# Second attention: the mixing of a group in two slots, V and VR in other slots, the chunks written out, and VectorE's last slot carried into the next chunk

## The chip, the cores and the metric

One Trainium2 chip, one core. TensorE (PE) does the matrix products and the transposes, VectorE (DVE), ScalarE (ACT) and GpSimd (POOL) the rest, SyncE (SP) issues most transfers. The metric is the device time in microseconds (us).

## The reference, cut to what matters

The program is a small network of four layers on x of 4 x 512 tokens x 128: an attention to a context of 154 rows, a mixture of 16 experts, a second attention to the same context, and a second mixture of 8 experts. The change lies in the third layer, the second attention:

```python
def _L1_xattn_ref(x, y, Wq, bq, Wk, bk, Wv, bv, W1, b1, W2, b2):
    ...                                   # 16 heads of 8 columns, B = 4, N = 512, M = 154
    q = (x @ Wq + bq).reshape(B, N, NUM_HEADS, HEAD_DIM)
    k = (y @ Wk + bk).reshape(B, M, NUM_HEADS, HEAD_DIM)
    v = (y @ Wv + bv).reshape(B, M, NUM_HEADS, HEAD_DIM)
    scores = jnp.einsum('bnhd,bmhd->bhnm', q, k) * scale
    attn = jax.nn.softmax(scores, axis=-1)
    out = jnp.einsum('bhnm,bmhd->bnhd', attn, v).reshape(B, N, IMAGE_DIM)
    h = jax.nn.relu(out @ W1 + b1)
    return h @ W2 + b2

x = x + _L1_xattn_ref(_layernorm(x, axis=-1), ctx_768, ...)
```

## The kernel before, in words

The kernel is one program with an instruction stream per engine, ordered by hand and tied together by counting semaphores; there is no scheduler. Every engine works off its stream in order, so an instruction that waits holds all behind it.

The second attention handles one batch element (a **chunk** b of 512 tokens) after the other. Its 16 heads are 4 **groups** g of 4, and the place (g, i) is a **slot**. In each engine's function `body` a slot holds one head's work, shifted against the other engines as a pipeline:

- PE, slot (g, i): the scores of the head after (`score`, L1939: four products of 128 queries x 154 keys, into one of two score buffers), then `turn_head` (L1952), which transposes the finished probabilities of head i of the group before (g-1), 128 keys at a time, into one of two PSUM banks; in slot i = 3 also the group's **rests**, the last 26 of the 154 keys of all four heads in one set. At i = 0 it also does `mix` of group g-2: four products of the heads' probabilities with V (L1962, "heads" below) and one of the rests (L1964), added up over the four groups of a chunk in one PSUM bank.
- DVE, slot (g, i): `scan`, the negated maximum of the scores (L1794, two instructions); the reciprocal of the denominators of the head before (L1799); `turn_out`, the copy of one turned head from PSUM to SBUF (L1805, `probs_t`; for the rests `probs_rt`); and its part of the events.
- ACT, slot (g, i): four exponentials with their sums (L1715). After the second it does its part of the events that PE issued a slot earlier.
- POOL multiplies the probabilities by the reciprocals (L1588, L1589).

**Events** are the small works of a chunk that `layer1_slots` gives to the slots: Q0 to Q3 and K0, K1 (queries and keys, of the next chunk but for Q3), V and VR (the values for the 128 first keys and for the rest), W1a, W1b and W2 (the two layers behind the attention, of the chunk before), XN, LT, LTT (norm, router logits of the last mixture and their transposes, of the chunk before). All events use one PSUM bank, `work1`, one after the other: PE's `use` waits until the event before has been taken out of the bank (`work1_free`). A Q is taken out by ACT and then by DVE (L1664, L1766), V and VR by ACT (L1672, four of L1680), W1a and W1b by ACT (L1686), W2 by DVE (L1771, then the start of a layer norm), LTT by DVE (L1787). W1a reads the output of the mixing of group 3, which ACT takes out in `mix_out` (L1697).

Chunk 0 and chunk 3 are written out, since they lack some events; chunks 1 and 2 run as two rounds of a hardware loop (`chunks`, L447). In DVE's `body` the copies and the event that belong to the last slot are done at the end of the chunk, before the next chunk's first `scan`. After chunk 3 the last two mixings and a last round of W1a, W1b, W2, XN, LT and LTT follow, now among the first products of the second mixture.

Of the kernel before, what the change touches and what calls it, by code (L numbers as in the profile page):

```python
# [35 lines left out]
BATCH, SEQ = 4, 512  # L36
# [102 lines left out]
def layer1_slots(post, nxt):  # L139

    return {
        (0, 0): ["Q3"], (0, 1): ["K0"] * nxt, (0, 2): ["K1"] * nxt, (0, 3): [],
        (1, 0): ["V", "VR"], (1, 1): ["W1a"] * post, (1, 2): ["W1b"] * post, (1, 3): ["W2"] * post,
        (2, 0): [], (2, 1): [], (2, 2): ["XN"] * post, (2, 3): ["LT"] * post,
        (3, 0): ["Q0"] * nxt, (3, 1): ["Q1"] * nxt, (3, 2): ["Q2"] * nxt, (3, 3): ["LTT"] * post,
    }
# [11 lines left out]
def program(nc, a, out):  # L161
# [8 lines left out]
    with stack:  # L170
# [236 lines left out]
        turned1_out = sem("turned1_out")  # L407
# [46 lines left out]
        def chunks_each(body):  # L454

            for b in range(BATCH):
                body(b, *FORM_OF[b])

        def row(x, b):

# [1109 lines left out]
        def attention1_pool(pool):  # L1570
            def split_keys(n, hi_ready):

                pool.wait_ge(hi_ready, n)
                nc.gpsimd.tensor_tensor(kq[:], kf[:], khi[:].bitcast(F32), ALU.subtract).then_inc(kq_ready, 1)

            def spread_keys(b, i, n, ahead=0):

                settled(pool)
                pool.wait_ge(kq_ready, n)
                dst = keys1[:, bass.ds(key_slot(b, ahead), 1), GH * i:GH * i + GH, :].rearrange("p a h j -> p (a h) j")  # L1580
                last = nc.gpsimd.tensor_tensor(dst, kq[:, i, :].bitcast(F32).unsqueeze(1).to_broadcast([P, GH, CTX]),
                                               head_mask[:].unsqueeze(2).to_broadcast([P, GH, CTX]), ALU.mult)
                last.then_inc(keys_ready, 1)

            def norm_head(b, g, i):
                pool.wait_ge(recip1_ready, 16 * b + (4 * g + i + 1))
                rows, r = probs1[g % 2][:, i, :, :], rden[g % 2][:, i, :].unsqueeze(2)
                nc.gpsimd.tensor_tensor(rests1[g % 2][:, :, i, 0:REM], rows[:, :, MAIN:CTX], r.to_broadcast([P, NT, REM]), ALU.mult)  # L1588
                nc.gpsimd.tensor_tensor(rows[:, :, 0:MAIN], rows[:, :, 0:MAIN], r.to_broadcast([P, NT, MAIN]), ALU.mult)\  # L1589
                    .then_inc(probs1_normed, 1)  # L1590

            def keep_logits(b, ready):
                settled(pool)
                pool.wait_ge(work1_free, ready)
                nc.gpsimd.tensor_copy(logits_t[:, bass.ds(b, 1), :].rearrange("p a n -> p (a n)"), gate_rows[0:E1, :])\
                    .then_inc(logits_kept, 1)

            def first():

                pool.wait_ge(l1_loaded, L1_LOADS)  # L1600
                split_keys(1, khi_ready)
                for i in range(QUADS):
                    spread_keys(0, i, 1)
                pool.wait_ge(y_out, BATCH)
                for n in range(2):
                    nc.gpsimd.memset(rests1[n][:, :, :, REM:RPAD], 0.0).then_inc(l1_const, 1)
                nc.gpsimd.memset(v1_main[:], 0.0).then_inc(l1_const, 1)
                nc.gpsimd.memset(v1_rem[:], 0.0).then_inc(l1_const, 1)

                nc.gpsimd.tensor_copy(ctx_cur[:], ctx_all[:, 0, 0:C_KEY]).then_inc(ctx_ready, 1)  # L1610

            def body(b, post, nxt):
                if post:
                    settled(pool)
                    pool.wait_ge(work1_free, uses1_before(b))
                    nc.gpsimd.tensor_copy(ctx_cur[:], ctx_all[:, bass.ds(b, 1), 0:C_KEY].rearrange("p a n -> p (a n)"))\
                        .then_inc(ctx_ready, 1)
                for g in range(GROUPS):
                    for i in range(GH):
                        step = GH * g + i  # L1620
                        if nxt and step == 4:
                            pool.wait_ge(keys_ready, QUADS * b + QUADS)
                            split_keys(b + 2, khi_ready)
                        if nxt and 5 <= step < 5 + QUADS:
                            spread_keys(b, step - 5, b + 2, ahead=1)
                        if post and (g, i) == (2, 0):
                            rstd(pool, b + 3 * BATCH, rstd_out)
                        if post and (g, i) == (3, 1):
                            keep_logits(b - 1, uses1_before(b) + USES1[post, nxt]["LT"])
                        norm_head(b, g, i)  # L1630
                        if not post:
                            xa_ends[0]((g, i))

            xa_ends = []

            def main(xa_end):
                xa_ends.append(xa_end)
                chunks(pool, body)

            def end(event):  # L1640
                if event == "rstd":
                    rstd(pool, 4 * BATCH, rstd_out)
                else:
                    keep_logits(BATCH - 1, uses1_before(BATCH) + END_USES1["LT"])
            return first, main, end

        def attention1_scalar(act):
# [88 lines left out]
            xa_ends = []  # L1736

            def main(xa_end):
                xa_ends.append(xa_end)
                chunks(act, body)  # L1740

            def end(event):
                if event == "mix":
# [5 lines left out]
        def attention1_vector(dve):  # L1749
# [61 lines left out]
            def body(b, post, nxt):  # L1811
                begins = isinstance(b, int) and b == 0
                slots, uses, before = layer1_slots(post, nxt), USES1[post, nxt], uses1_before(b)
                vec.begin(base[0] if begins else base[0] + (b - 1) * LN_MARKS)
                waiting, turns = [], []
                for g in range(GROUPS):
                    for i in range(GH):
                        begun = not (begins and g == 0)
                        scan(b, g, i)
                        if i:  # L1820
                            recip(b, g, i - 1)
                        elif begun:
                            recip(b, g - 1, GH - 1)
                        for args in turns:
                            turn_out(*args)
                        for event in waiting:
                            use(event, b, uses, before)
                        waiting = slots[g, i]
                        turns = [(b, g - 1, i)] * begun + [(b, g - 1, GH)] * (begun and i == GH - 1)
                        if post and (g, i) == (2, 1):  # L1830
                            out_second(b - 1, b + 3 * BATCH)
                        if not post:
                            xa_ends[0]((g, i))
                for args in turns:
                    turn_out(*args)
                for event in waiting:
                    use(event, b, uses, before)

            base, xa_ends = [], []

            def main(xa_end):
                xa_ends.append(xa_end)
                base.append(vec.base + vec.n)
                chunks(dve, body)
                vec.begin(base[0] + LN_MARKS * (BATCH - 1))
                recip(BATCH - 1, GROUPS - 1, GH - 1)
                for i in range(GH + 1):
                    turn_out(BATCH - 1, GROUPS - 1, i)
# [21 lines left out]
        def attention1_tensor(pe):  # L1870
# [82 lines left out]
                last.then_inc(turned1, 1)  # L1953

            def mix(b, g):

                pe.wait_ge(turned1_out, 20 * b + (5 * g + 5))
                if g % 4 == 0 and not (isinstance(b, int) and b == 0):
                    pe.wait_ge(mixed1_out, b)
                k = g % 4  # L1960
                for i in range(QUADS):
                    nc.tensor.matmul(acc1[RPAD * i:RPAD * i + RPAD, :], v1_main[:, GH * (RPAD + DH1) * i + RPAD * k:][:, 0:RPAD], probs1_t[:, i, :],  # L1962
                                     start=k == 0, stop=False)
                last = nc.tensor.matmul(acc1, v1_rem[:, V1_STEP * k:V1_STEP * k + D], probs1_rt[:], start=False, stop=k == GROUPS - 1)  # L1964
                if k == GROUPS - 1:
                    last.then_inc(mixed1, 1)
# [8 lines left out]
            def body(b, post, nxt):  # L1975
# [3 lines left out]
                for g in range(GROUPS):  # L1979
                    for i in range(GH):  # L1980
# [8 lines left out]
                        if i == 0 and not (begins and g < 2):  # L1989
                            if g == 2:  # L1990
                                pe.wait_ge(work1_free, before + uses["VR"])
                            mix(b, g - 2)
                        if not (begins and g == 0):
                            turn_head(b, g - 1, i)
                            if i == GH - 1:
# [5 lines left out]

            def main(xa_end):
                xa_ends.append(xa_end)
                chunks(pe, body)
                mix(BATCH - 1, GROUPS - 2)
                for i in range(GH + 1):
                    turn_head(BATCH - 1, GROUPS - 1, i)
# [548 lines left out]
```

## Time and profile before

| | |
|---|---|
| three timed runs | 855.01 us median (854.05 to 860.64) |
| the profiled execution | 859.07 us, its span on the core 856.9 us |
| first and last softmax of the second attention | 451.6 and 625.6 us after the span's start |
| busy share of the span: PE, DVE, ACT, POOL | 90%, 70%, 63%, 53% |
| mean granted TensorE clock | 0.955 of full speed |

The times further down are microseconds from the span's start. A timeline row gives the start, the duration, the engine, the line, the operation, its output and inputs, how many instructions were put together (x4), and in square brackets how long the engine was idle just before and whose work ended that. The second attention takes about 47 us a chunk.

### The profile page before, as it was taken

How to read it: one execution, taken by the hardware profiler on the slowest of the kernel's cores; microseconds unless marked ns; L12 is line 12 of the kernel's file. 1: busy time of each engine (PE TensorE's matmuls, PEld its weight loads, DVE VectorE, ACT ScalarE, POOL GpSimd, SP SyncE). 2: the span in 40 equal slices, each digit the busy share in tenths (PEclk: the TensorE clock that was granted, in tenths of full speed). 3: DMA queues.
4: the chain of work that ended last, by engine and by line, in shares of the span. 5: the costliest groups of instructions: out<-in, count | busy, mean ns of one | idle time of the engine just before them, and what ended most of it. 6: DMA issues, size and time to landing. Idle time of an engine off the chain costs nothing.

```text
span 856.9 us, 14024 instructions
## 1 busy us (share of the span) xinstructions
PE 771.2 (90%) x4169; PEld 575.0 (67%) x4169; DVE 601.6 (70%) x1444; ACT 538.1 (63%) x1656; POOL 456.4 (53%) x556
## 2 busy tenths in 40 slices
PE   8898999899998988999997788887978998999997
PEld 7776685676675766777776555555646676768785
DVE  2566758768664874867856768687847995888685
ACT  1457655646653664555567685766748886778785
POOL 0245544454443774666677675575537533555454
PEclk8879999999999999999995999999999999899999
DMA  9500000200000224323430000000000003122220
GB/s 216 186 1 1 1 2 1 101 1 1 3 1 2 87 73 143 109 98 122 164 131 0 1 1 2 0 0 2 1 1 1 0 2 112 39 62 75 62 74 26
DMA packets 18781, 40.75 MB, mean 48 GB/s; under 512 B 2656, under 2 KB 9056, under 8 KB 18336
## 3 DMA queue, kind: packets, MB, share of 16 engines
q1 hardware_dynamic: 16688, 36.81, 13.3%
q10 hardware_dynamic: 2032, 3.20, 1.6%
q8 instruction: 29, 0.48, 0.2%
q14 instruction: 32, 0.26, 0.1%
HBM read 38.76 MB, written 1.25 MB: 47 GB/s over the span
## 4 chain that ended last, share of the span: by engine, by line
PE 48%; DVE 22%; issue 10%; ACT 10%; POOL 8%; DMA 1%; DVEq 0%; POOLq 0%; SPq 0%; ACTq 0%
POOL h_lo L1428 7%; PE psum L496 5%; PE psum L498 5%; PE psum L497 5%; PE psum L1063 4%; PE psum L1100 3%; ACT probs L1715 3%; PE psum L2132 2%; PE psum L1153 2%; PE psum L2134 2%; PE psum L2133 2%; PE psum L1079 2%; PE psum L1071 2%; DVE neg_max L1794 2%; DVE h_lo L2272 2%
## 5 line engine op out<-in xcount | busy, mean ns | idle before, releaser
L1715 ACT ACTIVATE probs<-psum,neg_max 128x154 f32<-128x154 f32 x256 | 97.0, 404 | 37.8 <-DVE neg_max L1794 37.7
L1428 POOL TENSOR_TENSOR h_lo<-h,h_hi 128x512 fp32r<-128x512 f32 x68 | 87.8, 1291 | 50.1 <-ACT h_hi L1371 49.9
L673 ACT ACTIVATE probs<-psum,neg_max 128x150 f32<-128x150 f32 x256 | 95.2, 391 | 25.1 <-DVE neg_max L808 25.1
L2272 POOL TENSOR_TENSOR h_lo<-h,h_hi 128x512 fp32r<-128x512 f32 x40 | 54.1, 1352 | 59.4 <-ACT h_hi L2221 59.2
L546 POOL TENSOR_TENSOR rests<-probs,rden 128x88 f32<-128x88 f32 x64 | 21.4, 335 | 100.5 <-DVE rden L836 100.4
L2370 DVE TENSOR_TENSOR h<-psum,shares 128x512 f32<-128x512 f32 x80 | 53.9, 686 | 21.2 <-ACT psum L2211 18.9
L1589 POOL TENSOR_TENSOR probs<-probs,rden 128x512 f32<-128x512 f32 x64 | 66.7, 1042 | 0.0
L548 POOL TENSOR_TENSOR probs<-probs,rden 128x512 f32<-128x512 f32 x64 | 66.6, 1041 | 0.0
L1393 ACT ACTIVATE psum<-psum 128x512 f32<-128x512 f32 x64 | 37.3, 582 | 42.2 <-PE psum L498 41.6
L808 DVE TENSOR_REDUCE neg_max<-psum 128x2 f32<-128x300 f32 x128 | 54.6, 464 | 10.5 <-PE psum L498 9.2
L842 DVE COPY probs_t<-psum 128x512 f32<-128x512 f32 x64 | 43.2, 675 | 26.6 <-PE psum L1153 26.6
L1496 DVE TENSOR_TENSOR gated<-psum,shares 128x512 f32<-128x512 f32 x64 | 44.0, 688 | 24.3 <-ACT psum L1393 24.1
L2211 ACT ACTIVATE psum<-psum,b_cols 128x512 f32<-128x512 f32 x80 | 52.6, 658 | 12.7 <-PE psum L498 11.7
L1794 DVE TENSOR_REDUCE neg_max<-psum 128x2 f32<-128x308 f32 x128 | 54.9, 471 | 7.0 <-PE psum L1939 6.7
L496 PE MATMUL psum<-xt_bhi,w_both 128*128 (+1 forms) x136 | 56.6, 416 | 3.2 <-DVE h L1501 1.7
L1371 ACT ACTIVATE h_hi<-h 128x512 fp32r<-128x512 f32 x68 | 42.6, 627 | 25.4 <-DVE h L1501 20.8
L2132 PE MATMUL psum<-h_hi,w2s_hi 128*128 128x512 f32 x128 | 52.9, 413 | 5.0 <-DVE h_lo L2272 3.3
L1939 PE MATMUL psum<-keys,q 128*128 128x154 f32 (+1 forms) x256 | 49.7, 316 | 8.5 <-ACT probs L1715 6.7
L2221 ACT ACTIVATE h_hi<-h 128x512 fp32r<-128x512 f32 x80 | 49.9, 625 | 11.2 <-DVE h L2370 10.9
L1715 ACT ACTIVATION_READ_ACCUMULATOR probs<-psum,neg_max 128x1 f32 x256 | 56.2, 220 | 0.0
L1588 POOL TENSOR_TENSOR rests<-probs,rden 128x104 f32<-128x104 f32 x64 | 23.1, 361 | 60.9 <-DVE rden L1799 60.5
L1805 DVE COPY probs_t<-psum 128x512 f32<-128x512 f32 x64 | 43.0, 676 | 17.3 <-PE psum L1952 17.1
(262 smaller groups left out, 2337.2 us busy)
## 6 DMA issues: line engine op xcount, KB each, us to landing
shares<-share_dram SPq DMA_DIRECT2D x32, 512.0 KB, 3.7
shares<-share_dram SPq DMA_DIRECT2D x20, 256.0 KB, 3.4
raw<-in_w SPq DMA_DIRECT2D x2, 2048.0 KB, 11.1
raw<-in_w SPq DMA_DIRECT2D x1, 3264.0 KB, 12.8
share_first<-share_dram SPq DMA_DIRECT2D x8, 256.0 KB, 3.3
x_tok<-in_x SPq DMA_DIRECT2D x4, 256.0 KB, 14.9
act<-share_dram SPq DMA_DIRECT2D x4, 256.0 KB, 3.6
out<-x_tok SPq DMA_DIRECT2D x4, 256.0 KB, 3.1
```

The lines of the kernel that those rows point to most:

```text
L496: nc.tensor.matmul(dst, w[0], x[0], start=True, stop=False)
L548: nc.gpsimd.tensor_tensor(rows[:, :, 0:MAIN], rows[:, :, 0:MAIN], r.to_broadcast([P, NT, MAIN]), ALU.mult)\
L673: last = nc.scalar.activation(probs[g % 2][:, head, t, :], scores0[t][:, h, :], ACT.Exp, bias=neg_max[g % 2][:, head, t:t + 1], accum_out= ...
L808: nc.vector.tensor_reduce(neg_max[g % 2][:, pair, t], scores0[t], AX.X, ALU.max, negate=True)\
L1428: nc.gpsimd.tensor_tensor(h0_lo[e % SPLITS][:], h0[e % 2][:], h0_hi[e % SPLITS][:].bitcast(F32), ALU.subtract)\
L1589: nc.gpsimd.tensor_tensor(rows[:, :, 0:MAIN], rows[:, :, 0:MAIN], r.to_broadcast([P, NT, MAIN]), ALU.mult)\
L1715: last = nc.scalar.activation(probs1[g % 2][:, i, t, :], scores[i % 2][:, t, 0:CTX], ACT.Exp, bias=neg_max[g % 2][:, i, t:t + 1], accum_ou ...
L1794: nc.vector.tensor_reduce(neg_max[g % 2][:, i, t], scores[i % 2][:, t, 0:CTX], AX.X, ALU.max, negate=True)\
L2132: nc.tensor.matmul(dst, w[0], h, start=start, stop=False)
L2211: nc.scalar.activation(dst, up1[u % 4], ACT.Gelu_apprx_tanh, bias=b1_cols[:, u:u + 1]).then_inc(gelu_done, 1)
L2272: engine.tensor_tensor(h1_lo[u % 4][:], src[u % 4][:], h1_hi[u % 4][:].bitcast(F32), ALU.subtract)\
L2370: nc.vector.tensor_tensor(h1[u % 4][:], act1_held[u % 2], shares1[:, e % RING1, :], ALU.mult).then_inc(h1_done, 1)
```

## The change

Four things change, all in the second attention.

1. `layer1_slots`: V and VR leave slot (1, 0), where both stood. V now stands in (1, 1) behind W1a, VR in (1, 2) behind W1b. In chunk 0, which has no W1a and W1b, each stands there alone.
2. `mix` is split into `mix_heads`, which waits for the copies of the four heads alone, and `mix_rests`, which waits for the copy of the rests too. In slot i = 0 of groups 0, 2 and 3 only `mix_heads` is issued; `mix_rests` follows in slot i = 1, after the next scores and ahead of the next `turn_head`. In group 1 and after chunk 3 both are issued together, as before, but the heads still with the earlier wait. There are 16 mixings; 11 of them are spread over two slots.
3. The four engines' loops over chunks 1 and 2 become straight code (`chunks_flat`).
4. DVE's list of copies and events that belong to a chunk's last slot is kept and done in the next chunk's first slot, after its `scan` and reciprocal.

```diff
-        (1, 0): ["V", "VR"], (1, 1): ["W1a"] * post, (1, 2): ["W1b"] * post, (1, 3): ["W2"] * post,
+        (1, 0): [], (1, 1): ["W1a"] * post + ["V"], (1, 2): ["W1b"] * post + ["VR"], (1, 3): ["W2"] * post,
...
+        def chunks_flat(body):
+
+            body(0, 0, 1)
+            for b in range(1, BATCH - 1):
+                body(b, 1, 1)
+            body(BATCH - 1, 1, 0)
...
-                chunks(pool, body)
+                chunks_flat(body)
...
-                waiting, turns = [], []
+                waiting, turns = carried
...
-                        for event in waiting:
-                            use(event, b, uses, before)
-                        waiting = slots[g, i]
+                        for args in waiting:
+                            use(*args)
+                        waiting = [(event, b, uses, before) for event in slots[g, i]]
...
-                for args in turns:
-                    turn_out(*args)
-                for event in waiting:
-                    use(event, b, uses, before)
+                carried[:] = [waiting, turns]
...
             def mix(b, g):
-
-                pe.wait_ge(turned1_out, 20 * b + (5 * g + 5))
+                mix_heads(b, g)
+                mix_rests(b, g)
+
+            def mix_heads(b, g):
+
+                pe.wait_ge(turned1_out, 20 * b + (5 * g + 4))
...
+            def mix_rests(b, g):
+
+                pe.wait_ge(turned1_out, 20 * b + (5 * g + 5))
+                k = g % 4
                 last = nc.tensor.matmul(acc1, v1_rem[:, V1_STEP * k:V1_STEP * k + D], probs1_rt[:], start=False, stop=k == GROUPS - 1)
...
-                            mix(b, g - 2)
+                            mix_heads(b, g - 2)
+                            if g == 1:
+                                mix_rests(b, g - 2)
+                        if i == 1 and g != 1 and not (begins and g < 2):
+                            mix_rests(b, g - 2)
```

How the instructions stand, at three places. First PE in chunk 0, slots (3, 0) and (3, 1), where the mixing of group 1 stands. L1939 are scores, L1962 and L1964 the mixing, L1952 transposes, L496 to L498 the event Q0. Before:

```order
L1939 MATMUL psum<-keys1,q1 128x154 x4
L1962 MATMUL psum<-probs1_t,v1_main 32x512 x4
L1964 MATMUL psum<-probs1_rt,v1_rem 128x512
L1952 MATMUL psum<-ident,probs1_0 128x128 x4
L496 MATMUL psum<-xt_a_hi,wq1_hi 128x512
L497 MATMUL psum<-xt_a_lo,wq1_hi 128x512
L498 MATMUL psum<-xt_a_hi,wq1_lo 128x512
L1939 MATMUL psum<-keys1,q1 128x154 x4
L1952 MATMUL psum<-ident,probs1_0 128x128 x4
```

And of the change:

```order
L1948 MATMUL psum<-keys1,q1 128x154 x4
L1975 MATMUL psum<-probs1_t,v1_main 32x512 x4
L1961 MATMUL psum<-ident,probs1_0 128x128 x4
L503 MATMUL psum<-xt_a_hi,wq1_hi 128x512
L504 MATMUL psum<-xt_a_lo,wq1_hi 128x512
L505 MATMUL psum<-xt_a_hi,wq1_lo 128x512
L1948 MATMUL psum<-keys1,q1 128x154 x4
L1982 MATMUL psum<-probs1_rt,v1_rem 128x512
L1961 MATMUL psum<-ident,probs1_0 128x128 x4
```

The product of the rests has moved behind the group's first transposes, the event and the next scores, to just ahead of the second head's transposes.

Second, DVE from the last event Q2 of chunk 2 to the first slots of chunk 3. L1805 are the copies of turned heads and rests, L1787 the event LTT, L1794 the scans; the two L450 rows are the end of the loop. Before:

```order
L1766 SCALAR_TENSOR_TENSOR q1<-psum,cols1,q1 64x512
L1803 REGISTER_ALU
L1805 COPY probs1_t<-psum 128x512
L1803 REGISTER_ALU
L1805 COPY probs1_rt<-psum 128x512
L1786 REGISTER_ALU
L1787 ISA
L1787 COPY logits<-psum 128x32
L450 REGISTER_ALU
L450 COMPARE_AND_BRANCH
L1794 TENSOR_REDUCE neg_max0<-psum 128x2 x2
L1799 RECIPROCAL rden1<-den1 128x4
```

And of the change:

```order
L1773 SCALAR_TENSOR_TENSOR q1<-psum,cols1,q1 64x512
L1801 TENSOR_REDUCE neg_max0<-psum 128x2 x2
L1806 RECIPROCAL rden1<-den1 128x4
L1812 COPY probs1_t<-psum 128x512
L1812 COPY probs1_rt<-psum 128x512
L1794 COPY logits<-psum 128x32
L1801 TENSOR_REDUCE neg_max0<-psum 128x2 x2
```

The scan of the new chunk's first head now stands ahead of the two copies and LTT, and the register instructions of the loop are gone.

Third, PE in chunk 3 from slot (1, 0) to (1, 2). L1902 is V, L1905 VR, L1909 W1a and W1b. Before:

```order
L1962 MATMUL psum<-probs1_t,v1_main 32x512 x4
L1964 MATMUL psum<-probs1_rt,v1_rem 128x512
L1952 MATMUL psum<-ident,probs1_0 128x128 x4
L1902 MATMUL psum<-wv1,ctx_cur 128x128
L1905 MATMUL psum<-wv1,ctx_cur 32x128 x4
L1939 MATMUL psum<-keys1,q1 128x154 x4
L1952 MATMUL psum<-ident,probs1_0 128x128 x4
L1909 MATMUL psum<-xn_in,w1_1 128x512
L1939 MATMUL psum<-keys1,q1 128x154 x4
L1952 MATMUL psum<-ident,probs1_0 128x128 x4
L1909 MATMUL psum<-xn_in,w1_1 128x512
```

And of the change:

```order
L1975 MATMUL psum<-probs1_t,v1_main 32x512 x4
L1982 MATMUL psum<-probs1_rt,v1_rem 128x512
L1961 MATMUL psum<-ident,probs1_0 128x128 x4
L1948 MATMUL psum<-keys1,q1 128x154 x4
L1961 MATMUL psum<-ident,probs1_0 128x128 x4
L1918 MATMUL psum<-xn_in,w1_1 128x512
L1911 MATMUL psum<-wv1,ctx_cur 128x128
L1948 MATMUL psum<-keys1,q1 128x154 x4
L1961 MATMUL psum<-ident,probs1_0 128x128 x4
L1918 MATMUL psum<-xn_in,w1_1 128x512
L1914 MATMUL psum<-wv1,ctx_cur 32x128 x4
```

V and VR have gone from between the first transposes and the next scores to behind W1a and W1b, each ahead of the next slot's scores.

## Rows read from the trace of the kernel before

**Rows 1.** Busy time by stretch: window, length, engines busy (count), PEclk, DMA, GB/s.
```profile
448.00:472.00 24.00, 18.56 (x82) 16.14 (x82) 16.88 (x50) 18.83 (x85) 18.57 (x26) 0.50 0.00 0
541.00:588.00 47.00, 38.17 (x252) 26.45 (x250) 35.67 (x90) 32.67 (x149) 29.88 (x42) 1.00 0.00 0
```

**Rows 2.** Waits, 447 to 645: who waits for whom, total us, times, longest.
```profile
ACT probs L1715 <- DVE neg_max L1794: 37.7, 30, 2.9
```

**Rows 3.** Chain of waits, 445 to 650, its shares by line.
```profile
by line: ACT probs L1715 13.1%; issue 10.4%; DVE neg_max L1794 6.9%; PE psum L1964 6.7%; PE psum L1952 6.7%; PE psum L1962 6.6%; ACT q L1664 4.6%; DVE probs_t L1805 4.4%; PE psum L1939 3.6%; DVE xn_out L717 3.6%; PE psum L1913 3.5%; DVE q L
```

**Rows 4.** Timeline, chunk 2, slots (3, 0) and (3, 1): PE, DVE, ACT.
```profile
573.75 1.06 PE L1962 MATMUL psum<-probs_t,v_main 128*32 128x512 f32 x8 [0.59 <-DVE probs_rt L1805]
574.74 1.12 PE L1964 MATMUL psum<-probs_rt,v_rem 128*128 128x512 f32 x2
575.71 0.60 PE L1952 MATMUL psum<-ident,probs 128*128 128x128 f32 x4
...
573.01 0.68 DVE L1805 COPY probs_rt<-psum 128x512 f32<-128x512 f32 x1
...
578.55 0.86 DVE L1794 TENSOR_REDUCE neg_max<-psum 128x2 f32<-128x308 f32 x2
...
577.04 0.69 ACT L1664 ACTIVATE q<-psum,cols 128x512 fp32r<-128x512 f32 x1 [1.47 <-PE psum L498]
```

**Rows 5.** Timeline, chunk 0, slots (2, 0) to (2, 2): PE, DVE.
```profile
469.75 1.05 PE L1952 MATMUL psum<-ident,probs 128*128 128x128 f32 x4
...
474.49 0.60 PE L1952 MATMUL psum<-ident,probs 128*128 128x128 f32 x4
...
475.34 0.61 PE L1952 MATMUL psum<-ident,probs 128*128 128x128 f32 x4
...
475.13 0.69 DVE L1805 COPY probs_t<-psum 128x512 f32<-128x512 f32 x1 [1.89 <-PE psum L1952]
...
476.59 0.66 DVE L1805 COPY probs_t<-psum 128x512 f32<-128x512 f32 x1
```

**Rows 6.** Timeline, after chunk 3: PE's last two mixings.
```profile
626.65 1.07 PE L1962 MATMUL psum<-probs_t,v_main 128*32 128x512 f32 x8 [0.35 <-DVE probs_rt L1805]
...
632.88 1.06 PE L1962 MATMUL psum<-probs_t,v_main 128*32 128x512 f32 x8 [0.78 <-DVE probs_rt L1805]
```

**Rows 7.** Timeline, chunk 0, slots (1, 0) and (1, 1): PE's VR, DVE's scan.
```profile
464.99 0.66 PE L1905 MATMUL psum<-wv,ctx_cur 96*32 96x128 f32 x8 [1.42 <-ACT v_main L1672]
...
466.33 0.91 DVE L1794 TENSOR_REDUCE neg_max<-psum 128x2 f32<-128x308 f32 x2 [1.40 <-PE psum L1939]
```

**Rows 8.** Timeline, chunk 2, group 1 to W2: PE, ACT, DVE.
```profile
550.30 1.06 PE L1962 MATMUL psum<-probs_t,v_main 128*32 128x512 f32 x8 [0.97 <-DVE probs_rt L1805]
...
554.60 0.79 ACT L1680 ACTIVATE v_rem<-psum 32x32 f32<-32x32 f32 x4 [0.55 <-PE psum L1905]
...
562.01 0.69 DVE L1771 TENSOR_TENSOR x_tok<-psum,x_tok 128x512 f32 x1 [0.20 <-PE psum L1913]
```

**Rows 9.** Timeline, chunk 0 to 1 (491 to 493), chunk 2 to 3 (584 to 586): DVE, PE.
```profile
491.11 0.69 DVE L1805 COPY probs_t<-psum 128x512 f32<-128x512 f32 x1
...
492.45 1.06 PE L1962 MATMUL psum<-probs_t,v_main 128*32 128x512 f32 x8 [0.70 <-DVE probs_rt L1805]
...
584.08 0.69 DVE L1805 COPY probs_t<-psum 128x512 f32<-128x512 f32 x1
...
584.52 1.10 PE L1939 MATMUL psum<-keys,q 128*128 128x154 f32 x8
```

**Rows 10.** Timeline, first mixing and Q3 of chunk 2 (loop) and chunk 3 (straight).
```profile
539.31 1.07 PE L1962 MATMUL psum<-probs_t,v_main 128*32 128x512 f32 x8
...
542.60 0.69 ACT L1664 ACTIVATE q<-psum,cols 128x512 fp32r<-128x512 f32 x1 [1.07 <-PE psum L498]
...
585.55 1.06 PE L1962 MATMUL psum<-probs_t,v_main 128*32 128x512 f32 x8
...
588.84 0.69 ACT L1664 ACTIVATE q<-psum,cols 128x512 fp32r<-128x512 f32 x1 [0.61 <-PE psum L498]
```

More of the change, by code:

```diff
@@ L1739, in main @@
                 xa_ends.append(xa_end)
-                chunks(act, body)
+                chunks_flat(body)
             def end(event):
@@ L1833, in body @@
                             xa_ends[0]((g, i))
-                for args in turns:
-                    turn_out(*args)
-                for event in waiting:
-                    use(event, b, uses, before)
-            base, xa_ends = [], []
+                carried[:] = [waiting, turns]
+            base, xa_ends, carried = [], [], [[], []]
             def main(xa_end):
@@ L1843, in main @@
                 base.append(vec.base + vec.n)
-                chunks(dve, body)
+                chunks_flat(body)
+                waiting, turns = carried
+                for args in turns:
+                    turn_out(*args)
+                for args in waiting:
+                    use(*args)
                 vec.begin(base[0] + LN_MARKS * (BATCH - 1))
@@ L2003, in main @@
                 xa_ends.append(xa_end)
-                chunks(pe, body)
+                chunks_flat(body)
                 mix(BATCH - 1, GROUPS - 2)
```

## The prediction, made before the changed kernel had run

> **What bounds the kernel now.** I read first the busy times by stretch, to see which engine limits the second attention. In chunk 2 none does: of 47 us PE is busy 38.2, DVE 35.7, ACT 32.7 and POOL 29.9, all at full granted clock [rows 1]. So the time goes in handing work on. The waits say where: ACT stands 37.7 us in 30 stops for DVE's maxima [rows 2], more than a microsecond a stop. The chain of waits says what stands ahead of those: the two halves of the mixing, L1962 with 6.6% and L1964 with 6.7% of about 205 us, so some 13.5 us each [rows 3]; nearly every mixing lies on the path. The timeline of one group's start shows why [rows 4]. DVE copies the rests out, 573.01 to 573.69; the mixing begins at 573.75, PE having waited 0.59; the rests' product starts at 574.74; only at 575.71 come the transposes that DVE needs next. The event Q0 is queued behind them, ACT waits 1.47 us for it, and the next scan, behind Q0 on DVE, starts at 578.55. The mixing's own result is needed by nobody until the chunk ends.
>
> **A group's start with a Q behind it** (group 3 of chunks 0, 1 and 2). The heads no longer wait for the rests' copy: PE's wait of 0.59 goes. The rests' product leaves the place ahead of the transposes: 575.71 - 574.74 = 0.97. Transposes and Q0 come 1.56 earlier. ACT can use 1.47 of it, its whole idle time before Q0 [rows 4]; DVE's part of Q0 and the scan follow ACT. The rests' product then runs while PE would wait for DVE's part of Q0, so it is covered; without that cover it would cost its 0.97 again. Least 0.6 (only the wait goes), most 1.56; I take 1.47, as the idle time is read directly. Three times: **-4.4**.
>
> **A group's start with no Q behind it** (group 2 of chunk 0, group 3 of chunk 3). Again 0.97 leaves the path, and DVE has the idle time for it, 1.89 before its copy [rows 5]. But the next slot gives some back: PE goes from one head's transposes to the next in 475.34 - 474.49 = 0.85, and with the rests' product between them in 1.82, while DVE's slot is 476.59 - 475.13 = 1.46. So 0.36 is lost: 0.6 each, **-1.2**; from 0 (all given back) to 0.97 each.
>
> **Group 2 of chunks 1 to 3** also has the split, but there DVE stands behind W2: it took the W2 result at 562.01 after waiting only 0.20 [rows 8] and then works through a layer norm. What PE does sooner waits for DVE: **0**.
>
> **After chunk 3** the heads of the last two mixings start before the rests' copies. PE waited 0.35 and 0.78 there [rows 6], and the rests' copies end while the heads run: **-1.1**. The second mixture follows on the same streams, so its end moves along.
>
> **V and VR.** Chunk 0 has no W1a and W1b. Its VR stood 1.42 behind ACT's copy of V, and DVE's scan 1.40 behind the scores queued after VR [rows 7]. In two slots, each copy has a slot's time: **-1.4**.
> In chunks 1 to 3 the wait is not removed but set elsewhere, twice. V waits until ACT has taken W1a, VR until ACT has taken W1b, and ACT takes them only after the second exponential of the next slot; PE's next scores are queued behind each. ACT does the same copies as before; only its waits differ. Before there was one, 0.55 for VR [rows 8]. Now there is one for V, one for VR (both like that 0.55), and some 0.3 more, as W1b can't enter the bank before V is out and the scans behind come late: 1.4 in place of 0.55, +0.9 until W2 is taken at 562.01. Against that stands the start of this mixing: both halves are still issued together in group 1, but the heads go when the last head is copied, 0.6 sooner, and PE was idle 0.97 there [rows 8]. Net +0.3 a chunk, **+0.9**. Least: both waits hidden, -0.55 - 0.6 = -1.15 a chunk. Most: each holds DVE as long as the old one in chunk 0, 2 x 1.40 - 0.6 = +2.2 a chunk.
>
> **DVE's last slot carried over.** From chunk 2 to 3 DVE began its copies at 584.08, while PE made LTT and the scores (584.52, eight products in 1.10) [rows 9], and the heads began at 585.55 [rows 10]. Now DVE first waits for the first head's scores, about 585.05, scans (0.86 [rows 4]) and copies after it, from about 585.95; the heads can start at 586.65, 1.1 later, and 0.97 of rests is gone ahead of the transposes. Later by 0.15, with the reciprocal 0.2. The same from chunk 1 to 2: **+0.4**. From 0 to 1 there is no LTT and the scores were ready: the copies move from 491.11 by 0.96 (scan and reciprocal), the heads from 492.45 [rows 9] to 492.8, which is 0.35 against 0.97: **-0.6**. Behind the carried copies only LTT is queued; Q3 on PE waits for it, and has 0.5 to spare.
>
> **The loop written out.** From the first mixing of a chunk to ACT's Q3 it takes 542.60 - 539.31 = 3.29 inside the loop and 588.84 - 585.55 = 3.29 in chunk 3, which was straight code already [rows 10]. **0**, though the register instructions go. The Trainium skill (Advanced Engine Details and Errata, section Control Flow Timing) gives about 51 ns for a jump and 108 ns for a compare-and-branch; by it a stream would save some 0.27 us, an estimate. The trace shows none of that on the path.
>
> **Sum.** -4.4 - 1.2 - 1.1 - 1.4 + 0.9 + 0.4 - 0.6 = -7.4. The profiled execution took 859.07 us with a span of 856.9, and would take 851.7; it lies 4.06 above the median of the three runs, 855.01, against which I forecast **847.6 us**. Chance 0.60; its own range is 844 to 850.
>
> **Rivals.** *V and VR cost their most.* The two waits stand in series with W1a and W1b in each of three chunks, 2.2 instead of 0.3: -7.4 + 5.7 = -1.7, 853.3 us. For it: PE's stop at VR held up the scores in chunk 0 [rows 7]. Against it: PE's stop now falls where PE is not behind a mixing. 0.12.
>
> *V and VR cost nothing.* If PE reaches them when ACT has already taken W1a and W1b, the chunks gain 1.15 instead of losing 0.3: -7.4 - 4.4 = -11.8, 843.2 us. For it: PE and ACT both have a fifth of the stretch free or more [rows 1]. Against it: ACT takes W1a only a slot later, whatever PE does. 0.20.
>
> *TensorE falls to its lower clock level: slower.* At the start of this attention the granted clock was 0.50, the lower level of 1.2 GHz, for 24 us [rows 1], and four transposes took 1.05 against 0.60 later [rows 5], 1.75 times. If chunk 1 or 2 ran so, PE's 38.2 us would become 67, and a chunk would take up to 20 longer; as PE overlaps with waits I take half, 10. It decides from three quarters of a chunk at the lower level; two chunks give -7.4 + 20 = +12.6, 867.6 us. For it: the split breaks PE's runs, with one more place where PE can stop. Against it: chunk 2 kept 1.00 with PE idle 9 us [rows 1], and the change shortens idle time. The Trainium skill (TensorE: Matmul & The Clock Gate, section HAM oscillation) warns that products in bursts with waits between them fall back to the lower clock again and again, which speaks against this split; in chunk 2 the trace shows such bursts and no fall. 0.08.
>
> **How the numbers follow.** A measurement of this kernel can tell about 1% from no change, 8.6 us, so faster means below 846.5. Of the forecast's 0.60 some 0.22 lies below that; with the rival at 843.2 faster has 0.42. Within 1%: 0.38 + 0.12 = 0.50. Slower 0.08. The range goes down to 841.5 (843.2, with nothing given back at the starts without a Q, 0.7, and a spread of 1 between runs) and up to 854.5 (853.3 and that spread); it leaves out the clock's case and little else.
>
> **What would show it.** In group 3 of chunks 0 to 2 ACT's idle time before Q0 nearly gone, and the rests' product between the next scores and transposes with no wait behind it. Two stops of about half a microsecond on ACT, before V's and VR's copies, in chunks 1 to 3, and W2 taken as late after the mixing as 11.7 us (562.01 - 550.30 [rows 8]) plus 0.9. ACT's total wait for maxima some 5 us smaller. The prediction is wrong if these waits are over a microsecond each, if the transposes behind the rests' product make DVE wait in group 3, or if the granted clock in chunks 1 to 3 differs from now.

## The result and the profile after

The changed kernel took **845.33 us** (median of 4 runs, 843.89 to 848.83) against 857.53 for the kernel before (4 runs, 854.05 to 860.64): ratio 0.9871, interval 0.9825 to 0.9916. Twelve more runs, in a later session beside 17 of the kernel before, gave 848.54 against 854.97: 0.993, 0.9903 to 0.9956. Both intervals lie below 1: the change makes the kernel faster, by about 1%. The later figure is the narrower one, and the traces below agree with it.

The profiled execution took 848.83 us, with a span of 847.0 at a mean granted clock of 0.961; before it was 859.07, 856.9 and 0.955. To see where the 9.9 us of span went, I cut the second attention of both traces at events that exist in both: ACT's first exponential, the heads' products of a mixing, ACT's copy of a Q, DVE's taking of W2.

| stretch | before | after | forecast | measured |
|---|---|---|---|---|
| first exponential to chunk 0's first mixing (V, VR alone) | 20.90 | 19.61 | -1.4 | -1.29 |
| from there to Q0 (groups 2 and 3 of chunk 0) | 11.52 | 9.50 | -0.6 - 1.47 | -2.02 |
| Q0 to Q3, chunk 0 to 1 | 11.68 | 11.14 | -0.6 | -0.54 |
| Q0 to Q3, chunk 1 to 2 | 12.32 | 12.03 | +0.2 | -0.29 |
| Q0 to Q3, chunk 2 to 3 | 11.80 | 12.03 | +0.2 | +0.23 |
| Q3 to W2 taken, chunks 1, 2, 3 | 19.41, 19.41, 18.33 | 19.63, 19.63, 18.64 | +0.9 in all | +0.75 |
| W2 taken to Q0, chunk 1 | 15.13 | 14.01 | -1.47 | -1.12 |
| W2 taken to Q0, chunk 2 | 15.03 | 14.91 | -1.47 | -0.12 |
| W2 of chunk 3 to the last mixing | 25.71 | 24.02 | -0.6 - 1.1 | -1.69 |
| last mixing to the last W2 | 9.22 | 9.22 | 0 | 0 |
| the second attention in all | 190.46 | 184.37 | -7.4 | -6.09 |

The other 3.8 us of the span lie where the two kernels issue the same work: 0.9 ahead of the attention and 2.9 behind its last W2. The busy times by stretch show most of what differs there (before first, both about as far behind the last W2; window, length, busy PE, PEld, DVE, ACT, POOL with counts, granted clock, DMA share, GB/s):

```profile
800.00:820.00 20.00, 19.31 (x76) 14.48 (x75) 13.99 (x20) 14.49 (x25) 9.77 (x8) 0.91 0.21 61
```
```profile
793.00:813.00 20.00, 19.31 (x83) 14.67 (x82) 15.49 (x23) 15.71 (x27) 9.96 (x9) 1.00 0.19 56
```

PE is busy for the same 19.31 us of 20, but at a granted clock of 0.91 before and 1.00 after. Over all kernels here the time from the last W2 to the end lay between 211.9 and 214.8 us; the changed kernel had 211.9 in its first profile and 212.29 in its second, the kernel before 214.8. The three above 214 (the kernel before and experiments 3 and 4) are kernels without the split, but each shows a fall of the clock behind its last W2 that the others lack; experiment 2, without the split and without that fall, had 213.02, and those with the split had up to 213.37. So the first two medians, 12.2 us apart, hold time that the change didn't earn, and the attention's -6.1 (-5.9 in the second profile) is what it did.

**Group 3 of chunk 2**, the answer to [rows 4], from the second profile of the changed kernel, in which that stretch ran at full clock. The timeline, PE and ACT:

```profile
566.41 1.07 PE L1975 MATMUL psum<-probs_t,v_main 128*32 128x512 f32 x8
567.40 0.66 PE L1961 MATMUL psum<-ident,probs 128*128 128x128 f32 x4
567.82 0.48 PE L503 MATMUL psum<-xt_a_hi,wq_hi 128*128 128x512 f32 x1
...
568.59 0.57 PE L1948 MATMUL psum<-keys,q 128*128 128x154 f32 x4
569.00 1.06 PE L1982 MATMUL psum<-probs_rt,v_rem 128*128 128x512 f32 x2
569.90 0.60 PE L1961 MATMUL psum<-ident,probs 128*128 128x128 f32 x4
```
```profile
568.79 0.69 ACT L1671 ACTIVATE q<-psum,cols 128x512 fp32r<-128x512 f32 x1
```

The heads start with no wait, the transposes follow them at once, and ACT copies Q0 with no idle time before it, where it had 1.47. The rests' product stands behind the next scores and nothing brackets a wait on the transposes behind it. Here W2 to Q0 took 13.45 us: 1.58 less than before, 0.67 of it ahead of the heads and 0.91 behind. The wait that is gone was 0.59 of the 0.67, so group 2, whose share the forecast put at nothing, gave at most 0.1.

**The same place in the first profile** shows why only 0.12 was gained there. Busy times by stretch, first of before, then of after:

```profile
562.01:577.04 15.03, 12.19 (x76) 7.56 (x74) 13.11 (x38) 7.62 (x38) 10.30 (x14) 1.00 0.00 0
```
```profile
556.28:571.19 14.91, 12.83 (x74) 7.95 (x73) 13.10 (x38) 7.61 (x38) 9.35 (x14) 0.89 0.01 1
...
562.00:564.00 2.00, 1.09 (x7) 0.70 (x7) 2.00 (x7) 1.74 (x9) 1.23 (x2) 1.00 0.00 0
564.00:566.00 2.00, 1.48 (x11) 1.05 (x11) 1.51 (x5) 1.82 (x9) 1.49 (x3) 1.00 0.04 8
566.00:568.00 2.00, 2.00 (x7) 1.71 (x7) 2.00 (x6) 1.59 (x8) 1.19 (x2) 0.53 0.00 0
568.00:570.00 2.00, 2.00 (x11) 0.41 (x11) 1.36 (x4) 0.85 (x4) 0.74 (x3) 0.62 0.00 0
```

While DVE works through the layer norm behind W2, PE has less to do (1.09 and 1.48 of 2 us); then the granted clock falls to its lower level, 1.2 GHz, for some 3 us, just when the next group starts. The heads took 1.73 us there (568.14) and 1.07 above, and ACT waited 1.41 for Q0 again. In the kernel before, chunk 2 had kept 1.00 through the same place and chunk 1 had not (0.89); after, chunk 1 had 0.88 and gained 1.12. In both chunks 1 the fall was over before the heads began; there the stretch is 1.12 shorter (15.13 to 14.01), and with no fall 1.58 (15.03 to 13.45). Where the fall lies counts more than that there is one: experiment 3's chunk 2 had one just as early and took 14.96, no more than the 15.03 without any.

**V and VR in chunk 2**, the answer to [rows 8]. Two more lines of the timeline before, PE and DVE, and then the timeline of after, PE, ACT and DVE:

```profile
554.11 0.43 PE L1905 MATMUL psum<-wv,ctx_cur 96*32 96x128 f32 x8 [1.03 <-ACT v_main L1672]
...
554.95 0.86 DVE L1794 TENSOR_REDUCE neg_max<-psum 128x2 f32<-128x308 f32 x2 [1.36 <-PE psum L1939]
```

```profile
549.51 0.46 PE L1911 MATMUL psum<-wv,ctx_cur 96*128 96x128 f32 x2 [1.52 <-ACT hid_t L1693]
...
552.47 0.43 PE L1914 MATMUL psum<-wv,ctx_cur 96*32 96x128 f32 x8 [0.78 <-ACT hid_t L1693]
...
550.01 0.28 ACT L1679 ACTIVATE v_main<-psum 128x128 f32<-128x128 f32 x1 [0.64 <-PE psum L1911]
...
552.97 0.79 ACT L1687 ACTIVATE v_rem<-psum 32x32 f32<-32x32 f32 x4 [0.55 <-PE psum L1914]
...
550.20 0.86 DVE L1801 TENSOR_REDUCE neg_max<-psum 128x2 f32<-128x308 f32 x2 [1.36 <-PE psum L1948]
...
553.32 0.86 DVE L1801 TENSOR_REDUCE neg_max<-psum 128x2 f32<-128x308 f32 x2 [1.50 <-PE psum L1948]
...
556.28 0.69 DVE L1778 TENSOR_TENSOR x_tok<-psum,x_tok 128x512 f32<-128x512 f32 x1 [0.27 <-PE psum L1922]
```

The wait has become two: PE stands 1.52 for ACT's copy of W1a before V and 0.78 for that of W1b before VR, ACT then stands 0.64 and 0.55 for the products, and DVE's scan stands twice, 1.36 and 1.50, where it stood once. W2 is taken 12.56 after the mixing (543.72), and was 11.71.

**The carried slot** from chunk 1 to 2, the answer to [rows 9]. The timeline of after, PE and DVE:

```profile
532.10 1.10 PE L1948 MATMUL psum<-keys,q 128*128 128x154 f32 x8
534.27 1.06 PE L1975 MATMUL psum<-probs_t,v_main 128*32 128x512 f32 x8 [1.08 <-DVE probs_t L1812]
```
```profile
530.87 0.76 DVE L1773 SCALAR_TENSOR_TENSOR q<-psum,cols,q 64x512 fp32r<-64x512 f32 x1 [0.33 <-ACT q L1671]
532.57 0.86 DVE L1801 TENSOR_REDUCE neg_max<-psum 128x2 f32<-128x308 f32 x2 [0.94 <-PE psum L1948]
533.46 0.18 DVE L1806 RECIPROCAL rden<-den 128x4 f32<-128x4 f32 x1
533.56 0.66 DVE L1812 COPY probs_t<-psum 128x512 f32<-128x512 f32 x1
```

DVE is idle for 0.94 in front of the scores though the carried copy could be made, and PE then waits 1.08 for that copy before the heads.

The waits (engine, what it waited for, us in total, times, longest) answer [rows 2]:

```profile
ACT probs L1722 <- DVE neg_max L1801: 36.0, 35, 2.9
...
ACT q L1671 <- PE psum L505: 4.0, 6, 1.4
```

ACT's wait for maxima is only 1.7 smaller; its wait for a Q went from 7.4 to 4.0. The chain of waits answers [rows 3]:

```profile
by line: ACT probs L1722 15.1%; PE psum L1961 8.4%; DVE neg_max L1801 7.5%; PE psum L1975 6.9%; PE psum L1948 5.5%; DVE probs_t L1812 5.2%; DVE q L1773 5.0%; ACT q L1671 4.1%; DVE xn_out L724 3.9%; issue 3.6%; PE psum L1922 3.5%; PE psum L1
```

The rests' product, L1964 before with 6.7%, is no longer among these lines. The heads' still are (6.9%): they could not leave the path, since the transposes stay behind them.

### The profile page after: what moved, and what is told of

It is laid out like the page before. It is cut to its first block, busy times and chain, and to the rows that moved or that the text cites. A ratio compares the mean times of both kernels' runs of the same rounds, so it can differ in the third digit from the quotient of the medians.

```text
span 847.0 us, 13566 instructions
## 1 busy us (share of the span) xinstructions
PE 766.1 (90%) x4169; PEld 572.3 (68%) x4169; DVE 601.0 (71%) x1444; ACT 538.6 (64%) x1656; POOL 456.7 (54%) x556
## 4 chain that ended last, share of the span: by engine, by line
PE 49%; DVE 23%; ACT 10%; POOL 8%; issue 8%; DMA 1%; POOLq 0%; SPq 0%; DVEq 0%; ACTq 0%
POOL h_lo L1435 7%; PE psum L503 5%; PE psum L505 5%; PE psum L504 5%; ACT probs L1722 4%; PE psum L1070 4%; PE psum L1107 3%; PE psum L2154 2%; PE psum L1160 2%; PE psum L1086 2%; PE psum L2156 2%; PE psum L2155 2%; PE psum L1961 2%; PE psum L1078 2%; DVE neg_max L1801 2%
## 5 line engine op out<-in xcount | busy, mean ns | idle before, releaser
L1801 DVE TENSOR_REDUCE neg_max<-psum 128x2 f32<-128x308 f32 x128 | 54.9, 471 | 12.5 <-PE psum L1948 12.2
L849 DVE COPY probs_t<-psum 128x512 f32<-128x512 f32 x64 | 43.1, 674 | 26.0 <-PE psum L1160 26.0
L1948 PE MATMUL psum<-keys,q 128*128 128x154 f32 x256 | 48.2, 310 | 7.8 <-ACT probs L1722 7.1
L504 PE MATMUL psum<-xt_blo,w_both 128*128 (+1 forms) x136 | 54.6, 401 | 0.0
L1508 DVE TENSOR_TENSOR h<-gated,psum 128x512 f32<-128x512 f32 x68 | 46.8, 688 | 10.9 <-POOL h_lo L1435 5.6
```

Source lines behind the costliest of these rows:

```text
L504: nc.tensor.matmul(dst, w[0], x[1], start=False, stop=False)
L1801: nc.vector.tensor_reduce(neg_max[g % 2][:, i, t], scores[i % 2][:, t, 0:CTX], AX.X, ALU.max, negate=True)\
```

## The experiments

The theory: the split is the gain and more than all of it; V and VR in two slots cost in chunks 1 to 3, and the carried slot costs. The rivals: that the gain is the loop's, whose instructions go; and that part of it is no gain of the change but the clock outside the attention. The first three experiments each put one part of the change into the kernel before, and the fourth adds another to the third. All ratios are to the kernel before, run beside them (856.13 us, 29 runs, for experiments 1 to 4; 854.97 for the rest). The line numbers shift a little with each edit; the names of the tiles tell which instruction a row is.

**1. The split alone** (before, with `mix` split and its places changed, the rest as it was):

```diff
-                            mix(b, g - 2)
+                            mix_heads(b, g - 2)
+                            if g == 1:
+                                mix_rests(b, g - 2)
+                        if i == 1 and g != 1 and not (begins and g < 2):
+                            mix_rests(b, g - 2)
```

> The kernel before with the split of the mixing alone (V and VR, the loop and DVE's last slot as before). Theory (the split is the gain, sized as in the prediction): three starts of group 3 with a Q behind at -1.5, two without at -0.6, the two mixings after chunk 3 -1.1, three starts of group 1 at -0.6 since the heads no longer wait for the rests' copy; and, since DVE still copies ahead of the next scan, three chunk starts bounded by ACT's idle time before Q3, together -2.2: some -10.7 us, about as much as the whole change or more. Rival 1 (writing out the loop is the gain): 0 to -3 us. Rival 2 (a good part of the measured gain is the clock outside the second attention): from the first softmax to the last W2 of the attention at least 6 us shorter than before, the rest of the total as it falls.

Measured: 843.84 us (842.46 to 846.77), ratio 0.986, 0.9824 to 0.9896. The second attention took 180.95 in its trace, 9.5 less than before and 3.4 less than with the whole change. From Q3 to W2 it took 18.83, 18.80 and 17.74: 0.6 less a chunk. In chunk 2 all of it lies ahead of group 1's heads, which came 7.09 behind Q3 and not 7.70; from them to W2 it was 11.71 both times. That is the heads' earlier start. So the split carries more than the whole gain, and the rest of the change takes back about a third of it. The rival of the loop falls for this part, as the loop was still there.

**2. V and VR in two slots alone** (before, with the table of slots changed):

```diff
-        (1, 0): ["V", "VR"], (1, 1): ["W1a"] * post, (1, 2): ["W1b"] * post, (1, 3): ["W2"] * post,
+        (1, 0): [], (1, 1): ["W1a"] * post + ["V"], (1, 2): ["W1b"] * post + ["VR"], (1, 3): ["W2"] * post,
```

> The kernel before with V and VR moved alone. Theory: chunk 0 -1.4 us, chunks 1 to 3 +0.9 each for the two waits in place of one: +1.3 us, no difference that can be told. Rival (the move is worth something by itself): -3 us or more. In the trace ACT should stop about half a microsecond before V and before VR in chunks 1 to 3.

Measured: 857.06, ratio 1.002, 0.9992 to 1.0048. In the trace Q3 to W2 rose by 0.83, 0.83 and 0.89, and the start of chunk 0 fell by 1.65 (20.90 to 19.25); but there the granted clock was 0.72 against 0.51 before, so not all of that is the edit's (experiment 7 comes back to it). The whole time can't tell so small a sum; the stretches can.

**3. The chunks written out alone**, which tests the rival of the loop:

```diff
-                chunks(pe, body)
+                chunks_flat(body)
```

and the same for the three other engines.

> The kernel before with the loop written out alone. Theory as predicted: 0. Theory as revised by the trace of the change (from Q2 to the next mixing took 3.49 us over the loop's turn, 2.98 where the loop ends): -0.5 to -1 us. Rival 1 (written-out code is the gain): -4 us or more.

Measured: 854.34, ratio 0.9988, 0.9959 to 1.0016. The rival falls: no gain that can be measured. But one stretch changed, the start of chunk 2, where the loop turned back: Q0 to Q3 from 12.32 to 11.79, while chunk 0 to 1 and 2 to 3 stayed (11.68 and 11.67, 11.80 and 11.80). PE's timeline, first before at the turn and, last, at the loop's end, where the scores came at 584.52 [rows 9]; then with the chunks written out:

```profile
537.35 0.66 PE L1922 MATMUL psum<-ident,gate_rows 128*128 128x128 f32 x4 [0.43 <-DVE q L1766]
538.15 1.24 PE L1939 MATMUL psum<-keys,q 128*128 x8
...
584.11 0.66 PE L1922 MATMUL psum<-ident,gate_rows 128*128 128x128 f32 x4 [0.43 <-DVE q L1766]
```
```profile
532.53 0.66 PE L1929 MATMUL psum<-ident,gate_rows 128*128 128x128 f32 x4 [0.43 <-DVE q L1773]
532.94 1.10 PE L1946 MATMUL psum<-keys,q 128*128 128x154 f32 x8
```

From LTT to the scores PE took 0.80 at the turn and 0.41 at the other two places.

**4. The carry on top of 3**:

```diff
-                waiting, turns = [], []
+                waiting, turns = carried
...
-                for args in turns:
-                    turn_out(*args)
-                for event in waiting:
-                    use(event, b, uses, before)
+                carried[:] = [waiting, turns]
```

> The loop written out and DVE's last slot carried over, with the mixing whole and V and VR where they were. Theory: a carried slot makes the mixing at each chunk's start wait for two copies that now come after a scan, 1 to 1.3 us later at three chunk starts, so +3 us against the kernel with the loop written out alone. Rival (the earlier scan is what counts): -1 us or more against it.

Measured: 858.72, ratio 1.0033, 1.0006 to 1.006, so 4.4 over experiment 3. In the trace the two chunk starts behind chunks 1 and 2 took 13.53 against 11.79 and 11.80. With the mixing in one piece, the heads wait for the rests' copy too, which the carry makes later still (PE's timeline, chunk 1 to 2):

```profile
536.47 1.10 PE L1948 MATMUL psum<-keys,q 128*128 128x154 f32 x8
539.24 1.06 PE L1971 MATMUL psum<-probs_t,v_main 128*32 128x512 f32 x8 [1.67 <-DVE probs_rt L1812]
```

In the attention the four parts alone gave -9.5, +1.6, -0.8 and +4.8 (4 against 3), -3.9 in sum, and together -6.1. The single sums hold falls of the clock that differ from profile to profile. (Of the 4.8, 2.6 fell at the start of chunk 1, where the clock was 0.88.) With the split the carry is cheaper, as the heads wait for one copy less. So the next runs take single parts out of the changed kernel, beside that kernel itself, all on one chip.

**5. The changed kernel again.**

> The changed kernel once more, beside the three that follow. Theory (the sum of the pieces measured one by one: the split -12, V and VR +1, the loop -1 to -2, the carried slot +3 to +4): 845 to 849 us, behind the split alone. Rival (the pieces help each other): below 843.

Measured: 848.54 (12 runs), ratio 0.993, 0.9903 to 0.9956; its attention took 184.54. The time lies in the theory's range.

**6. Without the carry** (the changed kernel, with experiment 4's edit turned round):

```diff
-                waiting, turns = carried
+                waiting, turns = [], []
```

> The changed kernel with DVE's last slot done at the chunk's end again. Theory: the chunk starts get back what the carried slot takes, the heads' mixing right behind the scores: -2 to -4 us against the changed kernel, 842 us. Rival (with the split the carried slot is no loss, as the rests' copy no longer counts): within 1 us of it.

Measured: 844.59, ratio 0.9866, 0.9825 to 0.9907, which is 4.0 under experiment 5; the attention 181.07. The chunk starts took 10.94, 11.03 and 11.03, against 11.14, 12.03 and 12.03 with the carry: 0.2, 1.0 and 1.0, so 2.2 in all. The rest of the 3.5 between the two attentions lies where the edit is not: above all W2 to Q0 of chunk 1 took 16.30 in the repeat, at a clock of 0.79, and 14.07 here. In the timeline of chunk 1 to 2, PE and DVE, the copies now fill the time in which the scores are made, and the heads start behind the scores with no wait:

```profile
529.54 1.10 PE L1946 MATMUL psum<-keys,q 128*128 128x154 f32 x8
530.57 1.06 PE L1973 MATMUL psum<-probs_t,v_main 128*32 128x512 f32 x8
```
```profile
528.32 0.76 DVE L1773 SCALAR_TENSOR_TENSOR q<-psum,cols,q 64x512 fp32r<-64x512 f32 x1 [0.33 <-ACT q L1671]
529.11 0.69 DVE L1812 COPY probs_t<-psum 128x512 f32<-128x512 f32 x1
```

From the start of DVE's Q2 to the heads it is 2.25 here and 3.40 with the carry.

**7. V and VR back in their slot** (the changed kernel, with experiment 2's edit turned round).

> The changed kernel with V and VR back in slot (1, 0). Theory: chunk 0 +1.4 us, chunks 1 to 3 -0.9 each: -1.3 us against the changed kernel, 844 us. Rival (the move of V and VR is needed for the split's gain): +3 us or more.

Measured: 844.68, ratio 0.987, 0.9831 to 0.9909, 3.9 under experiment 5; the attention 181.65. Q3 to W2 took 18.71, 18.70 and 17.72: 0.9 a chunk less than in the changed kernel. At chunk 0's start V and VR apart do help: with both in one slot it took 19.99 to 20.90 (before and experiments 1, 3, 4 and 7), with the two slots 18.66 to 19.61 (the changed kernel twice, experiments 2 and 6). The clock differed there from 0.50 to 0.72. At 0.50 to 0.51 alone it is 20.51 to 20.90 against 19.59 and 19.61, so 0.9 to 1.3. So by the stretches V and VR back in their slot give -2.7 and about +1.1, which is near the theory's net -1.3; the rest of the 3.9 is not shown to be the edit's.

**8. One event for V and VR.** Each event takes the whole bank. So in the old order PE waits for ACT's copy of V before VR, and in the new one for that of W1a before V and of W1b before VR. Here VR's products go into the next 128 columns of the same bank, and ACT takes both out in one piece; no carry, V in slot (1, 0):

```diff
-        (1, 0): [], (1, 1): ["W1a"] * post + ["V"], (1, 2): ["W1b"] * post + ["VR"], (1, 3): ["W2"] * post,
+        (1, 0): ["V"], (1, 1): ["W1a"] * post, (1, 2): ["W1b"] * post, (1, 3): ["W2"] * post,
...
-                elif event == "VR":
...
-                        last = nc.tensor.matmul(dst[RPAD * i:RPAD * i + RPAD, 0:D], ctx_cur[:, C_ALL:C_ALL + RPAD], wv1[:],
+                        last = nc.tensor.matmul(dst[RPAD * i:RPAD * i + RPAD, D:2 * D], ctx_cur[:, C_ALL:C_ALL + RPAD], wv1[:],
```

> A candidate: the split and the loop written out, DVE's last slot at the chunk's end, and V and VR made in one event in slot (1, 0), into different columns of the same bank, so that ACT takes both out with one wait. Theory: the split alone was 843.8; the loop -1 to -2; the stop at VR, 1.4 us on DVE in chunk 0 and 0.55 to 1.4 in the others, goes, -3 to -5: 838 us. Rival (the stop at VR is covered by the mixing's wait): as fast as the split alone, 842 to 844.

Measured: **836.84** (835.36 to 838.1), ratio 0.9782, 0.9743 to 0.9822: faster than both kernels. The attention took 176.45, 4.6 less than in experiment 6, and Q3 to W2 18.04, 18.03 and 17.06, 1.6 a chunk less. Of the 1.6, 0.9 is the return to slot (1, 0), which experiment 7 shows by itself (18.71); the one event gives the other 0.7. The timeline of chunk 2, PE, ACT and DVE:

```profile
536.44 0.39 PE L1907 MATMUL psum<-wv,ctx_cur 96*128 96x128 f32 x2
536.75 0.42 PE L1909 MATMUL psum<-wv,ctx_cur 96*32 96x128 f32 x8
537.11 0.68 PE L1943 MATMUL psum<-keys,q 128*128 128x154 f32 x4
...
537.51 0.28 ACT L1679 ACTIVATE v_main<-psum 128x128 f32<-128x128 f32 x1
537.67 0.77 ACT L1685 ACTIVATE v_rem<-psum 32x32 f32<-32x32 f32 x4
...
537.60 0.86 DVE L1799 TENSOR_REDUCE neg_max<-psum 128x2 f32<-128x308 f32 x2 [0.27 <-PE psum L1943]
```

VR follows V, the scores follow VR, and the scan waits 0.27 where it waited 1.36 before, and 1.36 and 1.50 after. Of the 22.9 us between this profiled span and that of the kernel before, 14.0 lie in the attention. 6.8 lie ahead of it, where the clock of the first 100 us was 0.93 against 0.88, and 2.1 behind it; those are not put down to the edit. The medians differ by 18.1, so some 4 us of it are not located in the attention.

## Why the prediction came out as it did

It said 847.6 with -7.4 in the attention; the time was 845.33 at first and 848.54 in the repeat, and the attention gained 6.1 and 5.9. That the first time lies so near is partly luck: the clock behind the attention gave 2.9 in the profiled pair, and the attention itself 1.3 less than forecast.

- **A group's start with a Q behind it, -4.4: the mechanism is shown, the size depends on the clock.** Chunk 0 with its group 2 gave -2.02 for -2.07, and chunk 2 at full clock -1.58 for -1.47. In the profiled pair chunks 1 and 2 gave -1.12 and -0.12, so 1.7 of the term was missing, and the rows of 566 to 570 show the lower clock level in chunk 2's part of it.
- **Starts with no Q, and after chunk 3:** -1.69 for -1.7 in the profiled pair, and -1.26 in the repeat, so the near match owes something to chance.
- **V and VR:** chunk 0 -1.29 for -1.4 (0.9 to 1.3 over the profiles at the same clock), chunks 1 to 3 +0.75 for +0.9. The two half-microsecond stops on ACT were there (0.64, 0.55), and W2 came 12.56 behind the mixing for a forecast of 12.6. The two terms of the +0.3 a chunk came as forecast too: the move by itself costs 0.9 (experiment 7), and the split pays 0.6 of it (experiment 1).
- **DVE's last slot carried over:** -0.54 for -0.6 and +0.23 for +0.2, again a sum of two, each forecast somewhat too large: the split alone gives 0.76 at a later chunk's start (11.79 to 11.03, experiments 3 and 6) for 0.97, and the carry costs 1.0 for 1.1 to 1.2.
- **The loop written out, 0: this step was wrong.** From chunk 1 to 2 the forecast was +0.2 and the time -0.29, as the loop's one turn back cost 0.53. The rows chosen for it, [rows 10], start at the mixing, behind the branch and the scores, so they could not show it: both gave 3.29. The stretch that crosses the branch does. The estimate of 0.27, which the prediction had worked out from the Trainium skill (Advanced Engine Details and Errata, section Control Flow Timing), lies nearer to the 0.39 that PE lost at the turn than the 0 that I took, and under it.
- **ACT's wait for maxima, some 5 us smaller: wrong as a sign to look for.** It fell by 1.7. What the split shortened stood in ACT's wait for a Q, 3.4 less. The carried slot isn't the reason: without it (experiment 6) the stops for maxima were 31 and not 35, but 35.9 us in all, and a Q waited 1.6.

Of the rivals, V and VR costing nothing gave 843.2, near the first measurement for another reason: they cost about what was forecast, and most of the difference was the clock behind the attention. V and VR costing most did not happen. **TensorE at its lower level** did happen, but for some 3 us in a chunk (nearly 7 once, in chunk 1 of the repeat) and not for three quarters of it, and it neither needs the split nor always comes with it: experiment 3, with the mixing in one piece, had 0.89 in the same place of chunk 2, and experiment 8 and the repeat, with the split, had 1.00. The prediction had named a changed clock in chunks 1 to 3 as a sign of being wrong, and in chunk 2 it came. It had argued against the fall from chunk 2 alone [rows 1]; in the same trace chunk 1 already had one (0.89). The Trainium skill (TensorE: Matmul & The Clock Gate, section HAM oscillation) warns of such falls where bursts of products have waits between them. The traces agree in part: behind the layer norm, all ten profiles show a fall in chunk 1, and in chunk 2 six of ten, four of the six with the split and two of the four without it. What decides in which run chunk 2 falls is open, and so is whether the split makes it likelier.

## What to carry to other kernels

Order each engine's stream by who waits for a product, not by what belongs together: the rests' product, which nobody needed before the chunk's end, cost some 9 us in front of the transposes, with the wait for its operand. A wait on a shared bank isn't removed by moving its user to another slot, it is met there again; two results that fit in one bank and are taken out by one engine can be one use of it, which gave 0.7 us a chunk here. And take a change of several parts to pieces on the chip even when its sum is as forecast: here one part earned 9.5 us and two gave back a third.

## What the runs showed of the hardware

A turn of a hardware loop cost 0.53 us on the path between two chunks, 0.39 of it on PE between two products, and nothing at the loop's start or end (11.68 and 11.67, 11.80 and 11.80); in the kernel with the split the turn cost 0.35 (11.38 in experiment 1, 11.03 in experiment 6). The granted clock fell to its lower level for some 3 us within a 47 us chunk, in the same place but not in every run or chunk. From W2 to Q0 the changed kernel took 13.45 us without the fall, 14.01 where it was over before the heads began, 14.91 where it ran into them, and 16.30 where it lasted nearly 7 us (chunk 1 in the repeat, clock 0.79). Outside the part that was edited, the same work differed from profile to profile by 8.3 us ahead of the attention (444.9 to 453.2) and 2.9 behind it, so differences of a few microseconds are better read from stretches of the trace than from one time.
